# Graph attention kernel: six instead of five of 216 sender columns fetched row by row, and keep flags spread by TensorE

## The diff under test

The row-by-row pattern becomes six columns of 216, two in each round of three chunks. SyncE takes five groups of 16 rows of every such column, ScalarE three; ScalarE issues all of a chunk's share ahead of the exponential, where before it issued at most 16 rows there and the rest later. The keep flags for VectorE's receiver step are written to PSUM by TensorE as a product of the identity with the flags; ScalarE keeps only the small spread over the heads. At the start of the program, the second layer's weights of the perceptron are loaded by SyncE ahead of the receiver indices, and SyncE waits for all weights before it goes on.

```diff
-HALF = GANG // 2
-PATTERN = [(0, 0), (0, 2), (1, 0), (1, 2), (2, 1)]
+PATTERN = [(0, 0), (0, 2), (1, 0), (1, 2), (2, 0), (2, 2)]
-SHARE = [5, 5, 6, 5, 6]
+SHARE = 5
-SP_ROWS = [(ahead, j, g) for ahead, j in COMING for g in range(SHARE[j])]
-ACT_ROWS = [(ahead, j, h) for ahead, j in COMING for h in range(SHARE[j] * 2, P // HALF)]
+SP_ROWS = [(ahead, j, g) for ahead, j in COMING for g in range(SHARE)]
+ACT_ROWS = [(ahead, j, g) for ahead, j in COMING for g in range(SHARE, P // GANG)]
...
             load(0, 0)
+            sp.dma_start(R["w2g2"][0:F, :], A["L0_gnn_W2"]).then_inc(weights_in, 16)
+            sp.dma_start(R["w2g2"][F:2 * F, :], A["L0_gnn_G2"]).then_inc(weights_in, 16)
+            for k in range(2):
+                rows_k = slice(F * k, F * k + F)
+                sp.dma_start(b2[rows_k, :], column(A["L0_gnn_b2"]), **one).then_inc(weights_in, 16)
+                sp.dma_start(g2[rows_k, :], column(A["L0_gnn_g2"]), **one).then_inc(weights_in, 16)
+            sp.wait_ge(first_in, 16 * FIRST_WEIGHTS)
+            sp.wait_ge(weights_in, 16 * WEIGHTS)
             sp.wait_ge(padded, 2)
...
+        @block.tensor
+        def _(pe):
+            def spread_keep(c):
+                w = width(c)
+                wait(pe, z_ready, c)
+                if not isinstance(c, int):
+                    pe.sem_inc(pe_turn, 1)
+                keep_c = keep[:, bass.ds(start(c), w)]
+                at = 0
+                while at < F * w:
+                    t, room = at % w, min(512 - at % 512, F * w - at)
+                    if t or room < w:
+                        n = min(room, w - t)
+                        rhs = keep[:, bass.ds(start(c) + t, n)]
+                    else:
+                        n = room // w * w
+                        rhs = keep_c.unsqueeze(1).to_broadcast([P, n // w, w])
+                    last = nc.tensor.matmul(held_ps[:, at:at + n], R["ident"][:, :], rhs, start=True, stop=True)
+                    at += n
+                last.then_inc(keepf_ready, 1)
...
-            def spread_keep(c, b):
+            def kneg(c, b):
                 w = width(c)
                 keep_c = keep[:, bass.ds(start(c), w)]
-                nc.scalar.activation(rneg(w), keep_c.unsqueeze(1).to_broadcast([P, F, w]), ACT.Copy).then_inc(keepf_ready, 1)
                 nc.scalar.activation(narrow(knegf[b], w), keep_c.unsqueeze(1).to_broadcast([P, H, w]), ACT.Copy, bias=-BIG, scale=BIG)\
                     .then_inc(kneg_ready, 1)
...
-                    fetch(ahead_s, lots[b][0:2])
+                    fetch(ahead_s, lots[b])
                     act.wait_ge(exin_ready, c + 1)
...
                     if not (last and b + 1 >= B):
                         mish_head(c + 1, b1)
-                    fetch(ahead_s, lots[b][2:])
                     act.wait_ge(summed, c + 1)
```

More of the change, by code:

```diff
@@ L64 @@
 COMING = [divmod(LEAD + k, NPICK) for k in range(NPICK)]
-SP_ROWS = [(ahead, j, g) for ahead, j in COMING for g in range(SHARE[j])]
-ACT_ROWS = [(ahead, j, h) for ahead, j in COMING for h in range(SHARE[j] * 2, P // HALF)]
-SP_FIRST = [(0, j, g) for j in range(LEAD) for g in range(SHARE[j])]
-ACT_FIRST = [(0, j, h) for j in range(LEAD) for h in range(SHARE[j] * 2, P // HALF)]
+SP_ROWS = [(ahead, j, g) for ahead, j in COMING for g in range(SHARE)]
+ACT_ROWS = [(ahead, j, g) for ahead, j in COMING for g in range(SHARE, P // GANG)]
+SP_FIRST = [(0, j, g) for j in range(LEAD) for g in range(SHARE)]
+ACT_FIRST = [(0, j, g) for j in range(LEAD) for g in range(SHARE, P // GANG)]
 BIG = 1e30
@@ L453, in _ @@
                 act.dma_start(R["w1g1"][rows_k, F:2 * F], A["L0_gnn_G1"]).then_inc(first_in, 16)
[L454 to L459, removed]
             act.wait_ge(first_in, 16 * FIRST_WEIGHTS)
@@ L945, in attention @@
         act_turn = sem("act_turn")
+        pe_turn = sem("pe_turn")
         sp_turn = sem("sp_turn")
@@ L1059, in _, with body @@
                 pool.wait_ge(gathered[b], LAST_TWO[1].landed(b))
+        @block.tensor
[18 more added lines that the diff above has]
+                last.then_inc(keepf_ready, 1)
+            def body(at, last=False):
+                for b in range(B):
+                    if not (last and b + 2 >= B):
+                        spread_keep(at.chunk(b) + 2)
+            pe.wait_ge(prepared, 1)
+            spread_keep(0)
+            spread_keep(1)
+            body(FIRST)
+            with pe.Fori(0, SB) as s:
+                for u in range(ROUND):
+                    body(Body(s, u))
+            body(LAST_TWO[0])
+            body(LAST_TWO[1], last=True)
         @block.scalar
         def _(act):
-            def spread_keep(c, b):
+            def kneg(c, b):
                 w = width(c)
                 keep_c = keep[:, bass.ds(start(c), w)]
-                nc.scalar.activation(rneg(w), keep_c.unsqueeze(1).to_broadcast([P, F, w]), ACT.Copy).then_inc(keepf_ready, 1)
                 nc.scalar.activation(narrow(knegf[b], w), keep_c.unsqueeze(1).to_broadcast([P, H, w]), ACT.Copy, bias=-BIG, scale=BIG)\
@@ L1097, in registers @@
             def registers(name):
-                return [act.alloc_register(f"{name}_{q}") for q in range(HALF)]
+                return [act.alloc_register(f"{name}_{q}") for q in range(GANG)]
             def fetch(s, pieces):
-                for ahead, j, h in pieces:
+                for ahead, j, g in pieces:
                     m = (s + ahead) * NPICK + j
-                    if h == SHARE[j] * 2 and not (isinstance(m, int) and m < NPICK):
+                    if g == SHARE and not (isinstance(m, int) and m < NPICK):
                         act.wait_ge(placed, m + 1)
                         act.sem_inc(act_turn, 1)
[L1107 to L1112, removed]
+                    rows_at = registers(f"own{'' if isinstance(s, int) else 's'}{ahead}_{j}_{g}")
+                    act.reg_load(rows_at, R["picks"][g:g + 1, bass.ds(m, 1), :].rearrange("a i q -> a (i q)"))
+                    for q in range(GANG):
+                        at = act.snap(rows_at[q], donate=True, min_val=0, max_val=(NN - 1) * 4 * F)
+                        act.dma_start(fetched[j][g * GANG + q:g * GANG + q + 1, :].bitcast(u8), s_bytes[:, bass.ds(at, 4 * F)]).then_inc(fetched_in[j], 16)
             def body(at, last=False):
@@ L1145, in body @@
                         act.wait_ge(se_used, c + 1)
-                        spread_keep(c + 2, b2)
+                        kneg(c + 2, b2)
                     ahead, _ = at.after(b + 2)
@@ L1159, in _ @@
             act.wait_ge(prepared, 1)
-            spread_keep(0, 0)
+            kneg(0, 0)
             act.wait_ge(z_ready, 1)
-            spread_keep(1, 1)
+            kneg(1, 1)
             tanh(0, 0)
```

## The program it belongs to

```python
s_proj = jnp.einsum('nf,fhd->nhd', x, Ws) + bs
r_proj = jnp.einsum('nf,fhd->nhd', x, Wr) + br
se = s_proj[senders]
re = r_proj[receivers]
logits = jnp.einsum('ehd,d->eh', mish(se + re), aw) + ab[0]
lmax = jax.ops.segment_max(logits, receivers, num_segments=n)
ex = jnp.exp(logits - lmax[receivers])
denom = jax.ops.segment_sum(ex, receivers, num_segments=n)
alpha = ex / denom[receivers]
out = jax.ops.segment_sum(alpha[..., None] * se, receivers, num_segments=n)
```

## Where the time went without the edit

| what | value |
|---|---|
| median of 3 runs | 7171.48 us (7168.08 to 7179.19) |
| profiled execution | 7170.73 us, span 7169.4 us |
| VectorE busy | 4324.8 us (60%) |
| GpSimd busy | 3594.5 us (50%) |
| ScalarE busy | 2904.1 us (41%) |
| TensorE busy | 1118.9 us (16%) |
| row fetches issued by SyncE and by ScalarE | 6304 and 3040 |
| gather of one column (L1044) | 945 ns busy |
| TensorE clock granted in the attention | 0.5 of full |

### One profiled run, no edit

One profiled execution on the slowest core, in us unless ns is written; L12 is line 12 of the kernel. 1 busy time (PEld: TensorE's weight loads), 2 busy tenths in 40 slices (PEclk: granted clock), 3 DMA queues, 4 the chain that ended last, 5 costly groups with the idle time before them and its releaser, 6 DMA issues. The chain is left out here.

```text
span 7169.4 us, 64454 instructions
## 1 busy us (share of the span) xinstructions
PE 1118.9 (16%) x8383; PEld 509.1 (7%) x8383; DVE 4324.8 (60%) x4065; ACT 2904.1 (41%) x3445; POOL 3594.5 (50%) x3683
## 2 busy tenths in 40 slices
PE   8999992300000000000000000000000000000000
PEld 3444441200000000000000000000000000000000
DVE  7888885335555555555555555555555555555562
ACT  7999992123333333333333333333333333333340
POOL 3444105554555555555555555555555554555555
PEclk9999996555555555555555555555555555555555
DMA  8888883111221212221221222221221221221221
GB/s 229 252 251 252 255 265 81 36 42 46 66 58 56 66 57 57 66 58 56 66 58 56 66 57 56 66 58 56 67 57 56 66 58 56 66 57 56 66 77 45
DMA packets 326140, 630.21 MB, mean 88 GB/s; under 512 B 126683, under 2 KB 130292, under 8 KB 325550
## 3 DMA queue, kind: packets, MB, share of 16 engines
q1 hardware_dynamic: 200862, 501.41, 21.5%
q0 software_dynamic: 117904, 125.12, 8.1%
q10 hardware_dynamic: 7040, 0.89, 0.1%
HBM read 391.97 MB, written 235.04 MB: 87 GB/s over the span
## 5 line engine op out<-in xcount | busy, mean ns | idle before, releaser
L1044 POOL DMA_INDIRECT se<-s_proj,idx x2053 | 1940.3, 945 | 1695.2 <-DVE wse L1238 1095.6
L1044 POOL DMA_INDIRECT r_se<-s_proj,idx x1026 | 969.8, 945 | 860.7 <-DVE wse L1238 561.0
L1134 ACT ACTIVATE held_ps<-exin 128x96 f32<-128x96 f32 x135 | 34.2, 254 | 2192.6 <-issue 2092.4
L1185 DVE SCALAR_TENSOR_TENSOR rnew<-held_ps,rs 128x1536 f32<-128x1536 f32 x135 | 373.3, 2765 | 872.2 <-issue 540.3
L1354 PE MATMUL a_ps<-r_ident,r_state 128*4 128x128 f32 x1 | 0.4, 374 | 5614.5 <-DVE drop L1383 5614.5
L1217 DVE SCALAR_TENSOR_TENSOR work_ps<-work_ps,z 128x1536 f32<-128x1536 f32 x135 | 237.4, 1759 | 518.6 <-ACT work_ps L1095 358.9
L1141 ACT ACTIVATE arows<-mx 128x96 f32<-128x96 f32 x135 | 49.0, 363 | 1174.9 <-DMA states<-arows 1146.1
L1237 DVE COPY wse<-held_ps 128x96 f32<-128x96 f32 x135 | 34.7, 257 | 787.3 <-ACT held_ps L1134 777.2
L490 DVE TENSOR_TENSOR_SCAN sums<-keepb,sums,msg 128x1024 f32<-128x1024 bf16 x201 | 472.6, 2351 | 31.3 <-DVE msg L481 27.0
L1245 DVE TENSOR_TENSOR_SCAN work_ps<-work_ps,wse 128x1632 f32<-128x1632 f32 x135 | 479.1, 3549 | 4.7
L419 ACT ACTIVATE hidden<-h_ps,r_b1g 128x1024 f32<-128x1024 f32 x404 | 458.9, 1136 | 29.3 <-remote 26.0
(11 more groups left out here) (210 smaller groups left out, 5059.7 us busy)
## 6 DMA issues: line engine op xcount, KB each, us to landing
states<-arows SPq DMA_DIRECT2D x133, 864.0 KB
edges<-in_edge_attr SPq DMA_DIRECT2D x202, 512.0 KB, 4.3
sums<-rows SPq DMA_DIRECT2D x402, 256.0 KB
rs<-sums SPq DMA_DIRECT2D x133, 768.0 KB
fetched<-s_proj SPq DMA_DIRECT2D x6304, 0.2 KB
keepb<-keep SPq DMA_DIRECT2D x404, 128.0 KB, 3.0
fetched<-s_proj ACTq DMA_DIRECT2D x3040, 0.2 KB
se<-s_proj,idx POOLq DMA_INDIRECT x2053
```

Source lines behind the costliest of these rows:

```text
L1044: pool.indirect_dma_start(out=se[b][:, k, :], out_offset=None, in_=D["s_proj"], in_offset=bass.IndirectOffsetOnAxis(ap=node[:, k:k + 1], a ...
L1185: nc.vector.scalar_tensor_tensor(new, hold, 1.0, rs[b][:, 0:w, :].rearrange("p k f -> p f k"), ALU.subtract, ALU.mult).then_inc(rnew_ready, 1)
```

## Forecast, written ahead of the run

Row fetching on SyncE was taken to pace the attention loop. Added rows, less what waits absorb, cost 3.4 us a chunk net, about 430 us over 126 looped chunks, giving 7600 us, between 7250 and 7930.

## On the chip

New time over old: 1.0604, so slower.

The kernel takes 7605.25 us (median, 7594.42 to 7609.81) against 7171.42 us for the kernel before measured beside it: ratio 1.0604, 95% interval 1.0592 to 1.0615. It is 434 us slower.

What follows compares the result with a forecast made beforehand.

Steps and rivals of the forecast that it cites:

- The single gather saved: GpSimd's gathers in the attention loop: one of 211 per nine chunks goes, taking 945 ns off the path.
- the price of a row: SyncE's queue in the attention loop: 5.3 more rows a chunk at 0.63 to 0.75 us cost 3.3 to 4.0 us.
- a fixed price: SyncE's queue paces the loop: nine chunks take 52.8 us plus about 0.74 us for each SyncE row, whatever else runs.
- ScalarE absorbs its rows: Ahead of ScalarE's exponential: 16 more rows cost 11.5 us, mostly absorbed by moved rows, 1.43 us spread and 7.79 us wait.
- Flags on TensorE: Keep flags in the attention loop: idle TensorE hides its products; VectorE gets flags earlier, then waits for ScalarE's tail.
- the strongest way to a faster kernel: Attention loop: SyncE's lot no real bound, ScalarE's 1.43 us a chunk decides, ending near 6990 us; chance of faster 0.13.
- The first transfers: Program start: the new order of first transfers shifts the start by a few us at most.

## Afterwards

### Why the prediction was right in its time, and where its steps missed

**The time.** 7600 us was forecast and 7605.25 us measured (ratio 1.0604, 1.0592 to 1.0615). The forecast of 3.4 us more for each chunk of 24 edge columns met 3.3 us measured (44.8 for 41.5 us), and SyncE's row fetches alone grew by 3.3 us a chunk.

**The main cause.** It is the sixth column: 128 row fetches more in nine chunks, in queues that had no room. With the six columns alone, the flags still on ScalarE, the kernel took 7785.67 us, 621 us more than before. The single gather saved in nine chunks shortens nothing by itself, as GpSimd waited 12.3 us a chunk for tiles before (1044.6 us over 85 chunks) and 15.9 us after. What makes the rows dear is that they are issued beside the gathers: late in a lot of gathers a register move and a row's DMA took 0.70 us each, and with the pauses between them SyncE issued 6 rows in 16 us; without gathers they took 0.03 and 0.23 us, and it issued 21 rows in 9 us. With half of the gathers left out and every row kept, the kernel took 5989.92 us, 1615 us less than the kernel after. That is 1.1 us for each of the 1481 gathers left out; by this estimate the 14 gathers that the change saves are worth some 15 us.

**The step that missed: the price of a row.** The prediction took SyncE's queue as the pace and 0.63 to 0.75 us for each of its rows. The lower figure was called the rate without gathers, but its 10 us began with rows that were still slow; without gathers a row took 0.43 us (21 in 9 us). The queue was indeed full, and in this change its mean price hardly moved (0.74 us a row before, 0.73 us after), so the sum came out. But the price was no constant of that queue, and that it held here was in part luck. With six groups of 16 rows of a column on SyncE instead of five a fixed price gave 8640 us, and 7751.2 us was measured, with 64 rows in 40 us instead of 46; with four groups a fixed price gave 6660 us, and 7742.43 us was measured. Moving 10.7 rows a chunk either way loses about 140 us. With six groups VectorE waited 12.3 us a chunk for SyncE's load, with four 19.8 us for ScalarE's exponential: at five groups the two queues are close to balance, and to either side one of them holds the loop. The rows were added to both queues together; the reason given for the loss, SyncE's rows alone, was too narrow.

**The step that missed: ScalarE absorbs its rows.** The prediction let ScalarE's wait for SyncE's store (7.79 us), the spread taken over and the rows moved forward take up most of the 16 rows more ahead of the exponential. The store wait fell only from 8.9 to 8.0 us a chunk, and VectorE's wait for the exponential rose from 6.1 to 13.4 us: both queues grew, so the store came later too. Most of that rise was paid by another wait, VectorE's for flags and receivers, which fell from 6.7 to 2.0 us; the prediction had named this exchange too. Still, that place was no mistake of the change. With the rows put behind the exponential the kernel took 8177.74 us, since they then met the gathers which that exponential sets off, and ScalarE's part of mish came late by it.

**Flags on TensorE.** The prediction had TensorE's products hide and VectorE wait for ScalarE elsewhere instead, and named 180 us of ScalarE time saved as the strongest way to a faster kernel. Alone in the kernel before they gained 19 us (ratio 0.9971, 0.9960 to 0.9982); the rest became longer waits, of ScalarE for SyncE's store and of VectorE for ScalarE's mish. In the kernel after no wait of VectorE's between 2000 and 5500 us is put down to TensorE. This step held.

**The first transfers.** A shift of a few us was forecast; the attention began 2.5 us later. This held.

**What stays open.** Flags, placement and first transfers together took 180 us off the kernel with the columns alone (7785.67 to 7605.25 us); how they share it when there are six columns was not measured. Why an issue stalls late in a lot of gathers was not shown either: the trace shows the queue's register moves stalled as well as its DMAs, not what holds them.

### What to carry to other kernels

Before work is moved from an engine to DMA queues, see whether that engine waits: a GpSimd that waits 12 us a chunk for buffers gains nothing by its own time from a gather less, and what its gathers cost lay here in the queues that they slow. A price per issue read as a mean is only good beside the same neighbours; read it in windows with and without the other traffic. Where two queues and a gather share the transfers, shift the load a step both ways before one queue is called the bottleneck.

### What the runs showed of the hardware

Single-row fetches from SyncE and ScalarE went out at 21 and 20 in 9 us without gathers, and at 6 and 9 in 16 us late in a lot of gathers, though the gathers moved little (12.1% of 16 DMA engines' time in that window). In the first part of a lot of gathers the rows still went at 2 a us: SyncE issued 16 from 3006 to 3014 us, with 8 columns gathered in that time. The slow rate needs no second queue: from 3014 to 3021 us in the kernel before SyncE issued 3 rows, ScalarE none. The Trainium skill, page "DMA: Bandwidth & Descriptors", section "Issuing engines are not separate DMA queues", says that transfers started by the scalar, sync and gpsimd engines run on the same 16 DMA engines and interleave, and that using several engines saves only issue time. The trace agrees that the queues are not independent, with 0.70 us for 0.23 us a row's DMA issue beside the gathers; but here the issue time itself was the cost.

A function of ScalarE's comes only after the row issues ahead of it in its program, so slow fetches of 256 bytes delay functions that have no part in them: by 24.26 us in the run with the rows behind the exponential.
